# Moving 25 fills of a weight matrix from ScalarE's matching stage to SyncE's degree stage, with 258 weight additions ahead of the experts

## The chip, the cores and the metric

The kernel runs on one core of a Trainium2 chip. The metric is device time in microseconds (us) of one execution. A profile is one more execution, recorded by the hardware profiler; it has a time of its own.

The engines are named as in the profile: PE (TensorE; PEld is its weight load), DVE (VectorE), ACT (ScalarE), POOL (GpSimd), SP (SyncE). SPq, ACTq and POOLq are the parts that issue DMAs on an engine's behalf. The core has 16 DMA engines that serve every queue.

## The reference, cut to what matters

A network of four layers, each a graph convolution and a feed-forward part, on 3125 nodes of 256 features and 50000 edges that are sorted by destination:

```python
edge_index = jnp.stack([src, dst])
x = x + _L0_gnn_ref(_layernorm(x), edge_index, ...)      # attention over the edges, 4 heads
x = x + _L0_ffn_ref(_layernorm(x)[None], ...)[0]
x = x + _L1_gnn_ref(_layernorm(x), edge_index, ...)      # four GCN convolutions: needs counts
x = x + _L1_ffn_ref(_layernorm(x)[None], ...)[0]         # 16 experts, 2 for each node
x = x + _L2_gnn_ref(_layernorm(x), edge_index, edge_weight, ...)  # two weighted GCN blocks: needs weights
x = x + _L2_ffn_ref(_layernorm(x)[None], ...)[0]
x = x + _L3_gnn_ref(_layernorm(x), edge_index, edge_type_8, ...)
x = x + _L3_ffn_ref(_layernorm(x)[None], ...)[0]
```

What the change touches is how two dense matrices of 3125 x 3125 cells come about in DRAM, one row and one column for each node: `count_cells` says how many edges join two nodes (for layer 1), `weight_cells` what the weights of these edges sum to (for layer 2).

## The kernel before, in words

**The two matrices.** Both are first filled and then added to. `weight_cells` is filled in T = 25 blocks of 128 rows by `fill_weights`, one DMA each, 1562.5 KB, out of one prepared stripe in SBUF; fill 0 waits until the stripe is there (`striped`). Every fill counts into the semaphore `weights_filled`. The edges are worked through in 391 tiles of 128 (ET tiles with padding in groups of U). POOL adds a tile with one indirect DMA that accumulates in DRAM: `add_counts` (L504) into `count_cells`, `add_weight` (L1276) into `weight_cells`.

**POOL's program.** POOL runs a program of its own and takes no part in the barriers between the stages. `add_windows` issues the 391 count additions, in the order of the tiles, as soon as the matching has made the cells of a group of eight (`cells_ready`); then it waits for the landing of all, fetches a few heavy cells (`heavy.fetch`, L1016), and issues the weight additions 0 to BEFORE_EXPERTS − 1 = 283. The first of them waits for all 25 fills. Additions go in windows of WIN = 4 (`await_window`): a window starts when the one two before it has landed, and a part of the previous one that is read from data, so at most eight additions are in flight.

In layer 1's feed-forward part POOL waits for the list of expert rows, and then goes through 64 slots of experts: a gather of rows (L2767) eight ahead of the work, a scatter of results (L2778), and three weight additions in every four slots (L2781), 48 in all. Then it issues the rest (L2783), which is 391 − 284 − 48 = 59 additions, and waits for all to land.

**The stages of the other engines.** SP, ACT, PE and DVE go through stages (`stage`). At the end of each every one of the four drains, counts up `phase_done` and waits until all four have. So what an engine issues in a stage holds up the barrier until it is issued, though not until it has landed. The stages that matter here, in order:

- the *matching* (from about 65 to 339 us; `cells_and_degrees`, ahead of L1206): all four engines find for each edge its cell, its count and its weight, tile by tile. ACT compares tiles (`same.compare`) and, after every second group, issues one fill (L1206). One queue, ACT's, carries the fills.
- the *degree stage* (about 339 to 343 us; L1233): short work by PE, DVE and ACT on the degrees of the nodes. SP issues `next_load`, which is layer 0's load of X (L1456).
- *layer 0* (about 343 to 780 us): its first DVE instruction that reads XN (L1489) waits for `weights_filled` and for X.
- *layer 1's convolutions* (from 870 us): SP waits until all counts have landed (`clear_semaphores`, L1680) and the barrier passes that on to the others. The blocks of `count_cells` are loaded from here on.
- *layer 1's experts* (from about 1396 us): after the barrier behind the list. DVE's first step is a large addition (L2882); PE waits for POOL's gathers.
- *layer 2* (from about 1842 us): SP issues a few loads of parameters (L2325 to L2330), waits for the landing of all weight additions (L2336), and loads blocks of `weight_cells` (L2347, L2349).

POOL's tail is followed by the sorting of edges for layer 3 (L2288), and the layers 2 and 3 follow with no more count or weight additions.

Of the kernel before, what the change touches and what calls it, by code (L numbers as in the profile page):

```python
# [24 lines left out]
T = 25  # L25
# [6 lines left out]
U = 8  # L32
# [11 lines left out]
NT = ET // WIN  # L44
PARTS = 4
BLOCK_CELLS = 128 * N
BEFORE_EXPERTS = 284
HEADS, GROUPS = 8, 64
C4 = HEADS * GROUPS // 128
DIGITS = 5  # L50
# [16 lines left out]
def wide(a, p, k, n):  # L67

    return a.rearrange("p (a n) -> p a n", a=1).broadcast_to([p, k, n])
# [41 lines left out]
def bufs(nc, ctx, tag):  # L111
    def sb(name, shape, dt=F32):
        return ctx.enter_context(nc.sbuf_tensor(f"{tag}_{name}", shape, dt))

    def ps(name, shape, dt=F32):
        return ctx.enter_context(nc.psum_tensor(f"{tag}_{name}", shape, dt))

    def sem(name):
        return ctx.enter_context(nc.semaphore(f"{tag}_{name}"))

    return sb, ps, sem
# [387 lines left out]
def add_windows(nc, g, e):  # L509
# [11 lines left out]

    add_weights(nc, g, 0, BEFORE_EXPERTS)


def fill_weights(nc, g, act, e, j):

    if j == 0:
        act.wait_ge(e.striped, 1)
    act.dma_start(g.weight_cells[j * 128:(j + 1) * 128, :],
                  e.stripe[:, e.middle - j * P:e.middle - j * P + N]).then_inc(g.weights_filled, 16)  # L530
# [614 lines left out]
def cells_and_degrees(nc, g, e, others, prepare, next_load):  # L1145

    with ExitStack() as ctx:
        sb, ps, sem = bufs(nc, ctx, "deg")  # L1150
        iota = sb("iota", [128, 128], BF16)
        ohl = sb("ohl", [128, 2, U, 128], BF16)
        hots = sb("hots", [128, 2, U, PARTS, T], BF16)
        pdeg = ps("pdeg", [128, 512])
        hot_ready, hot_used, opened = (sem(m) for m in ("hot_ready", "hot_used", "opened"))
        same = Earlier(nc, g, e, ctx)
        norms = (RowNorm(nc, ctx, "dstn", g.XN, e.dst_gathered, e.all_dst, 4, 17, 1),
                 RowNorm(nc, ctx, "srcn", e.XS, e.rows_loaded, 32, 20, 33, 5))
        with stage(nc, g) as block:
            @block.sync  # L1160
            def _(sp):
                same.load(sp, others)

            @block.vector
            def _(dve):
                same.start(dve)
                nc.vector.tensor_copy(iota[:, :], g.iota[:, 0:128])
                dve.drain()
                for n in range(NW):
                    if n >= 2:  # L1170

                        dve.wait_ge(hot_used, n - 1)
                    cols = slice(n * U, (n + 1) * U)
                    nc.vector.tensor_tensor(ohl[:, n % 2], wide(iota[:, :], 128, U, 128), deep(e.qd[:, cols], 128, U, 128),
                                            ALU.is_equal)
                    nc.vector.tensor_tensor(hots[:, n % 2, :, 0, :], wide(iota[:, 0:T], 128, U, T),
                                            deep(e.rd[:, cols], 128, U, T), ALU.is_equal)
                    dve.drain()
                    for k in range(1, PARTS):
                        last = nc.vector.tensor_tensor(hots[:, n % 2, :, k, :], hots[:, n % 2, :, 0, :],  # L1180
                                                       e.value[:, cols, k:k + 1].broadcast_to([128, U, T]), ALU.mult)
                    last.then_inc(hot_ready, 1)
                    e.out.hots(dve, n)
                    if n >= 1:
                        same.close(dve, n - 1)
                    for norm in norms:
                        norm.step(dve, n)
                    if n == 6:
                        prepare(dve)
                dve.drain()  # L1190
                same.close(dve, NW - 1)
                dve.wait_ge(opened, 1)
                nc.vector.tensor_scalar(g.dinv1[0:P], pdeg[0:P, 0:T], 1.0, 1e-12, ALU.add, ALU.max)
                nc.vector.tensor_reduce(g.dinv2[0:P], pdeg[0:P, T:PARTS * T].rearrange("p (a t) -> p t a", t=T), AX, ALU.add)
                g.heavy.flags(dve, pdeg[0:P, 0:T], e.out.sums[0:P, 0:T])
                nc.vector.tensor_scalar(g.dinv2[0:P], g.dinv2[0:P], 1.0, None, ALU.add)

            @block.scalar
            def _(act):
                for k in range(ET):  # L1200
                    same.compare(act, k)
                    if k % U == U - 1:
                        for norm in norms:
                            norm.root(act, k // U)
                        if k // U % 2 == 0:
                            fill_weights(nc, g, act, e, k // U // 2)  # L1206

            @block.tensor
            def _(pe):

                pe.wait_ge(same.copied, 1)
                nothing = same.nothing
                nc.tensor.matmul(pdeg[:, 0:PARTS * T], nothing[:, :], nothing[:, 0:PARTS * T], start=True, stop=False)
                for k in range(ET + same.BEHIND):
                    if k < ET:
                        same.score(pe, k)
                    m = k - same.BEHIND
                    if m >= 0:
                        same.add(pe, m)
                    if m >= 0 and m % U == U - 1:  # L1220
                        n = m // U
                        pe.wait_ge(hot_ready, n + 1)
                        for u in range(U):
                            last = nc.tensor.matmul(pdeg[:, 0:PARTS * T], ohl[:, n % 2, u, :],
                                                    hots[:, n % 2, u].rearrange("p a t -> p (a t)"),
                                                    start=False, stop=False, skip_group_check=True)
                        last.then_inc(hot_used, 1)
                        e.out.add(pe, n)
                e.out.close(pe)
                nc.tensor.matmul(pdeg[:, 0:PARTS * T], nothing[:, :], nothing[:, 0:PARTS * T], start=False,  # L1230
                                 stop=True).then_inc(opened, 1)

        positive, d1, d2 = sb("positive", [128, T]), sem("d1"), sem("d2")  # L1233
        with stage(nc, g) as block:
            @block.sync
            def _(sp):
                next_load(sp)

            @block.tensor
            def _(pe):  # L1240
                g.heavy.sum_totals(pe, pdeg)

            @block.vector
            def _(dve):
                g.heavy.rank(dve)
                nc.vector.tensor_scalar(positive[0:P], g.dinv2[0:P], 0.0, None, ALU.is_gt)
                dve.drain()
                nc.vector.tensor_tensor(g.dinv2[0:P], g.dinv2[0:P], positive[0:P], ALU.mult)
                dve.drain()
                nc.vector.scalar_tensor_tensor(out=g.dinv2[0:P], in0=g.dinv2[0:P], scalar=1.0, in1=positive[0:P],  # L1250
                                               op0=ALU.add, op1=ALU.subtract).then_inc(d1, 1)
                dve.wait_ge(d2, 2)
                nc.vector.reciprocal(g.dinv1[0:P], g.dinv1[0:P])
                nc.vector.reciprocal(g.dinv2[0:P], g.dinv2[0:P])
                dve.drain()
                nc.vector.tensor_tensor(g.dinv2[0:P], g.dinv2[0:P], positive[0:P], ALU.mult)
                g.heavy.number(dve, pdeg)
                dve.wait_ge(g.counts_filled, 16 * ACT_FILLS)
                dve.wait_ge(g.counts_filled_too, 16 * (T - ACT_FILLS))

            @block.scalar
            def _(act):
                act.wait_ge(d1, 1)
                nc.scalar.activation(g.dinv1[0:P], g.dinv1[0:P], ACT.Sqrt).then_inc(d2, 1)
                nc.scalar.activation(g.dinv2[0:P], g.dinv2[0:P], ACT.Sqrt).then_inc(d2, 1)
# [14 lines left out]
def add_weights(nc, g, first, last):  # L1280


    @g.block.gpsimd
    def _(pool):
        for t in range(first, last):
            add_weight(nc, g, pool, t)
        if last == EC + 1:
            await_all(pool, g.weights_added)
# [1352 lines left out]
def layer1_ffn(nc, g, a):  # L2641
# [6 lines left out]
    with ExitStack() as ctx:  # L2648
# [95 lines left out]
        with ExitStack() as sub:  # L2744
# [20 lines left out]
            def _(pool):  # L2765
# [8 lines left out]
                for n in range(SLOTS):  # L2774
# [5 lines left out]
                    if n % 4:  # L2780
                        add_weight(nc, g, pool, BEFORE_EXPERTS + n // 4 * 3 + n % 4 - 1)  # L2781

            add_weights(nc, g, BEFORE_EXPERTS + SLOTS // 4 * 3, EC + 1)  # L2783

# [936 lines left out]
```

## Time and profile before

| what | value |
|---|---|
| median of 3 runs | 3716.07 us (3714.04 to 3721.13) |
| the profiled execution's time | 3711.06 us |
| its span, first to last instruction | 3709.3 us |
| mean granted TensorE clock | 0.826 of full speed |
| busy: PE / DVE / ACT / POOL | 2892.3 / 1730.2 / 917.4 / 2309.6 us |
| moved | 451.91 MB, mean 122 GB/s |

A row of a timeline has the start in us, the duration in us, the engine, the line of the kernel, the operation, what it writes and reads, and in brackets the idle time of the engine just before it with what ended it. "issue" means that the profile shows no event that the engine waited for. A row of a group has the count, the busy time in us, the mean of one in ns, and the idle time before all of them. A row of a DMA queue has packets, MB, and the time that the packets took as a share of 16 engines' time in the window. A row of a table by stretch has its bounds, its length, the busy time of each engine with the number of instructions, the granted clock, the busy share of the DMA engines, and GB/s.

### The profile page before, as it was taken

What the parts mean: (1) busy time and instruction counts of PE and PEld (TensorE: products, weight loads), DVE (VectorE), ACT (ScalarE), POOL (GpSimd) and SP (SyncE); (2) the same over time, 40 slices, a digit from 0 to 9 for tenths busy, and PEclk for the clock granted to TensorE, in tenths of its full rate; (3) what the DMA queues carried; (4) which work ended last, traced back from release to release, by engine and by line L of the source; (5) the groups of instructions that cost most, each with busy time, mean ns of one, the idle gap of its engine ahead of it and who ended that gap; (6) DMA issues with size and microseconds to landing.
All of it is one profiled execution on the core that took longest, in us unless ns stands there. A gap on an engine that the chain in (4) does not pass through costs nothing.

```text
span 3709.3 us, 57859 instructions
## 1 busy us (share of the span) xinstructions
PE 2892.3 (78%) x20290; PEld 2165.2 (58%) x20291; DVE 1730.2 (47%) x4547; ACT 917.4 (25%) x2203; POOL 2309.6 (62%) x1858
## 2 busy tenths in 40 slices
PE   4778446825999953992499999979998888885897
PEld 3456425625988953992388888865554433334565
DVE  7997765332776751113511122234444644444344
ACT  4665221123575411331401000012220000001121
POOL 5787888886888887778755556650021777771221
PEclk9767577767999956996699999989999756565899
DMA  8655222225686564887344643311224433337241
GB/s 321 191 145 142 1 1 13 9 1 137 150 218 149 118 129 104 240 231 168 57 148 156 214 160 125 138 52 39 72 87 134 148 104 104 104 104 176 78 139 65
DMA packets 294145, 451.91 MB, mean 122 GB/s; under 512 B 166628, under 2 KB 222731, under 8 KB 280160
## 3 DMA queue, kind: packets, MB, share of 16 engines
q1 hardware_dynamic: 129386, 298.54, 25.1%
q0 software_dynamic: 160032, 105.16, 17.6%
q10 hardware_dynamic: 4464, 44.80, 3.0%
q8 instruction: 153, 2.51, 0.3%
q14 instruction: 110, 0.90, 0.1%
HBM read 319.95 MB, written 127.88 MB: 121 GB/s over the span
## 4 chain that ended last, share of the span: by engine, by line
POOL 26%; PE 23%; issue 11%; DMA 5%; DVE 3%; SPq 1%; ACT 1%; DVEq 0%; POOLq 0%; ACTq 0%
POOL weight_cells L1276 8%; POOL slots_dram L2288 8%; POOL g3a_got L1326 8%; PE f2m_pR L3109 5%; PE f3e_pH L3544 3%; PE f2m_pR L3081 3%; PE f3e_pY L3553 3%; PE g_acc L2386 3%; DMA g3a_got<-relations,g3g_idx 2%; PE f2m_pO L3092 1%; PE f1e_pH L2830 1%; PE g3g_pp L1339 1%; PE f1e_pY L2853 1%; DMA slots_dram<-sort_rec,sort_row 1%; POOL f1e_xs L2767 1%
## 5 line engine op out<-in xcount | busy, mean ns | idle before, releaser
L504 POOL DMA_INDIRECT count_cells<-cells_count,added_row x391 | 642.1, 1642 | 163.0 <-issue 118.3
L1276 POOL DMA_INDIRECT weight_cells<-added_weight,added_row x391 | 639.2, 1635 | 138.0 <-issue 115.4
L2386 PE MATMUL g_acc<-g_H,g_blocks 125*125 125x256 f32 x2500 | 555.4, 381 | 10.9 <-DMA g_blocks<-weight_cells 10.9
L2288 POOL DMA_INDIRECT slots_dram<-sort_rec,sort_row x392 | 377.4, 963 | 269.8 <-DMA slots_dram<-sort_rec,sort_row 135.0
L2386 PEld LDWEIGHTS g_acc<-g_H,g_blocks 125*125 125x125 f32 x2500 | 467.2, 188 | 79.9 <-DMA g_columns<-in_L_gnn_ln_b 11.3
L1326 POOL DMA_INDIRECT g3a_got<-relations,g3g_idx x388 | 374.8, 966 | 192.7 <-issue 107.8
L1339 PE MATMUL g3g_pp<-g3a_got,g3g_hot 128*125 128x256 f32 x840 | 418.7, 617 | 93.2 <-DMA g3a_got<-relations,g3g_idx 72.1
L1339 PEld LDWEIGHTS g3g_pp<-g3a_got,g3g_hot 128*125 128x125 f32 x840 | 190.0, 274 | 322.1 <-DMA g3a_got<-relations,g3g_idx 302.3
L1368 DVE TENSOR_TENSOR X<-X,g3g_pp 125x256 f32 x420 | 176.8, 421 | 258.7 <-PE g3g_pp L1339 220.5
L1988 ACT CAST g_blocks<-g_blocks 128x3125 f16<-128x3125 uint16 x85 | 235.9, 2793 | 114.7 <-DMA g_blocks<-count_cells 114.6
L2453 DVE SCALAR_TENSOR_TENSOR g_tmp<-g_acc,dinv,g_b 125x256 f32<-125x256 f32 x50 | 24.2, 484 | 444.7 <-PE g_acc L2386 444.7
L3258 POOL DMA_INDIRECT g3a_got<-relations,g3a_first x32 | 30.3, 947 | 283.2 <-SPq L3043 273.7
L1101 ACT ACTIVATE X<-same_scores 128x128 bf16<-128x128 f32 (+3 forms) x392 | 166.3, 440 | 114.9 <-PE same_scores L1090 95.8
L1905 PE MATMUL g_acc<-parts,g_blocks 125*128 125x128 bf16 (+1 forms) x3750 | 172.1, 208 | 7.7 <-issue 4.4
L1905 PE MATMUL g_acc<-XN,g_blocks 125*128 125x64 bf16 (+1 forms) x3750 | 171.1, 207 | 7.9 <-issue 7.9
L3109 PE MATMUL f2m_pR<-f2m_w,f2m_tT 128*125 128x512 f32 x400 | 175.4, 593 | 1.1 <-ACT f2m_tT L3152 1.0
L1905 PEld LDWEIGHTS g_acc<-parts,g_blocks 125*128 125x128 f16 x3750 | 166.8, 99 | 11.6 <-issue 5.2
L1905 PEld LDWEIGHTS g_acc<-XN,g_blocks 125*128 125x128 f16 x3750 | 167.1, 99 | 10.8 <-issue 7.1
L2890 DVE TENSOR_TENSOR f1e_ys<-f1e_pY,f1e_b 128x256 f32<-128x256 f32 x64 | 27.2, 425 | 271.4 <-PE f1e_pY L2853 165.6
L1088 PE MATMUL same_scores<-edges_other,edges_own 128*128 128x128 bf16 (+3 forms) x392 | 141.0, 373 | 11.4 <-DMA edges_other<-digits_dram 11.4
L3521 POOL DMA_INDIRECT out_x<-f3e_ys,f_to x32 | 31.3, 980 | 184.9 <-DVE f3e_ys L3601 184.9
L3360 ACT COPY f3g_xT<-f3g_psT 128x250 f32<-128x250 f32 x25 | 9.2, 368 | 515.4 <-PE f3g_psT L3338 515.4
(772 smaller groups left out, 5380.8 us busy)
## 6 DMA issues: line engine op xcount, KB each, us to landing
g_blocks<-weight_cells SPq DMA_DIRECT2D x49, 1562.5 KB, 6.9
g_blocks<-count_cells SPq DMA_DIRECT2D x85, 781.2 KB, 5.4
weight_cells<-edges_stripe ACTq DMA_DIRECT2D x25, 1562.5 KB
f1e_w<-in_L_ffn_w SPq DMA_DIRECT2D x68, 512.0 KB, 5.3
relations<-f2m_ys SPq DMA_DIRECT2D x25, 896.0 KB
f_w<-in_L_ffn_w SPq DMA_DIRECT2D x16, 1024.0 KB, 8.5
count_cells<-edges_XT POOLq DMA_DIRECT2D x19, 781.2 KB, 31.8
relations<-zeros SPq DMA_DIRECT2D x10, 1000.0 KB
```

Source lines behind the costliest of these rows:

```text
L504: pool.indirect_dma_start(out=rows, out_offset=bass.IndirectOffsetOnAxis(ap=g.cell_row[:, t:t + 1], axis=0), in_=g.cell_count[:, t:t + 1], ...
L1088: nc.tensor.matmul(self.scores[:, k % self.SCORES, 0:n - lo + 128], own[:, j, n:n + 128], other[:, j, lo:n + 128], start=True, stop=False, ...
L1101: self.nc.scalar.activation(self.same[:, k % self.SAME, 0:n], self.scores[:, k % self.SCORES, 0:n], ACT.Relu, accum_out=self.found[:, k:k ...
L1276: pool.indirect_dma_start(out=rows, out_offset=bass.IndirectOffsetOnAxis(ap=g.cell_row[:, t:t + 1], axis=0), in_=g.cell_weight[:, t:t + 1] ...
L1326: pool.indirect_dma_start(out=got[:, j, :], out_offset=None, in_=table[:, :], in_offset=bass.IndirectOffsetOnAxis(ap=idx[:, n:n + 1], axis ...
L1339: last = nc.tensor.matmul(pp[0:P, n // 2 % BANKS, half], hot[:, j, :], got[:, j, :], start=True, stop=True)
L1368: nc.vector.tensor_tensor(part, part, pp[0:P, n // 2 % BANKS, half], ALU.add).then_inc(added if n % 2 else first_added, 1)
L1905: last = nc.tensor.matmul(acc[:, i % ACCS, 0:WIDTH[p]], blocks[0:P, place(p, j), t * P:t * P + 128], part(p, t, k), start=(t == 0 and k == ...
L1988: nc.scalar.copy(blocks[:, at, 0:N], counts[:, at, 0:N]).then_inc(halved, 1)
L2288: pool.indirect_dma_start(out=g.slots_dram[:, :], out_offset=bass.IndirectOffsetOnAxis(ap=self.row[:, c:c + 1], axis=0), in_=self.rec[:, c ...
L2386: last = nc.tensor.matmul(acc[0:P, i % 3, 0:D], blocks[0:P, i % BLOCKS, t * P:(t + 1) * P], H[p][0:P, t, :], start=(t == 0), stop=(t == T ...
L3109: last = nc.tensor.matmul(pR[0:P, chunk_place(n), :], tT[:, (t - 1) % 3, k, :], w[:, k, 2 * c:2 * c + 2, :].rearrange("p r n -> p (r n)"), ...
```

## The change

The fills are no longer issued by ACT during the matching, one for every two groups. All 25 are issued by SP in the degree stage, back to back, right behind its load of X. Their data, size, target and semaphore are the same. `fill_weights` is called with SP in the place of ACT, and the wait for `striped` is now SP's.

The constant BEFORE_EXPERTS goes from 284 to 258. With it POOL issues 258 weight additions ahead of the experts, 48 among them as before, and 85 behind them, in the place of 59.

```diff
-BEFORE_EXPERTS = 284
+BEFORE_EXPERTS = 258
...
                     if k % U == U - 1:
                         for norm in norms:
                             norm.root(act, k // U)
-                        if k // U % 2 == 0:
-                            fill_weights(nc, g, act, e, k // U // 2)
...
             @block.sync
             def _(sp):
                 next_load(sp)
+                for j in range(T):
+                    fill_weights(nc, g, sp, e, j)
```

## Rows read from the trace of the kernel before

**Rows 1.** The page: chain that ended last by engine, and the costliest group.
```profile
POOL 26%; PE 23%; issue 11%; DMA 5%; DVE 3%; SPq 1%; ACT 1%; DVEq 0%; POOLq 0%; ACTq 0%
...
L504 POOL DMA_INDIRECT count_cells<-cells_count,added_row x391 | 642.1, 1642 | 163.0 <-issue 118.3
```

**Rows 2.** Busy time by stretch: layer 0, the wait behind it, and ahead of the experts.
```profile
343.00:780.00 437.00, 281.71 (x1388) 216.22 (x1388) 257.91 (x675) 108.16 (x237) 361.58 (x231) 0.75 0.26 11
780.00:870.00 90.00, 0.00 (x0) 0.00 (x0) 0.00 (x0) 0.00 (x0) 71.33 (x47) 0.50 0.22 0
1396.00:1447.00 51.00, 0.00 (x0) 0.00 (x0) 6.37 (x1) 0.00 (x0) 43.37 (x26) 0.50 0.36 52
```

**Rows 3.** Timelines of POOL, DVE and SP where layer 1, experts and layer 2 start.
```profile
863.82 1.54 POOL L504 DMA_INDIRECT count_cells<-cells_count,added_row  x1 [0.30 <-issue]
...
870.54 0.08 DVE L2083 MEMSET g_blocks<- 128x30 f16 x1 [90.88 <-SPq L104]
...
1446.57 1.01 POOL L2767 DMA_INDIRECT f1e_xs<-table,f_node  x1 [0.31 <-issue]
...
1838.30 0.98 POOL L2288 DMA_INDIRECT slots_dram<-sort_rec,sort_row  x1 [6.01 <-issue]
...
1841.84 2.81 SPq L2347 DMA_DIRECT2D g_blocks<-weight_cells  x5
```

**Rows 4.** POOL's groups by line, in 65 to 339 us and in 340 to 480.
```profile
L504 POOL DMA_INDIRECT count_cells<-cells_count,added_row x113 | 206.4, 1826 | 70.8 <-issue 32.3 <-DMA count_cells<-cells_count,added_row 25.5 <-DVE added_row L1142 13.0
...
L504 POOL DMA_INDIRECT count_cells<-cells_count,added_row x73 | 113.0, 1548 | 29.7 <-issue 24.1 <-DMA count_cells<-cells_count,added_row 5.6
```

**Rows 5.** Instructions of the fill's line: shortest, median, longest in ns; first and last start.
```profile
L529 ACTq DMA_DIRECT2D weight_cells<-edges_stripe x25: 326/331/363, 69.4 to 334.8; - x25
```

**Rows 6.** Timeline of POOL beside the first fills.
```profile
89.86 2.37 POOL L504 DMA_INDIRECT count_cells<-cells_count,added_row  x1 [7.74 <-DMA count_cells<-cells_count,added_row]
...
114.42 1.54 POOL L504 DMA_INDIRECT count_cells<-cells_count,added_row  x1 [16.52 <-DMA count_cells<-cells_count,added_row]
```

**Rows 7.** Timelines of SP and POOL around the load of X.
```profile
339.25 0.84 SPq L1456 DMA_DIRECT2D X<-in_x  x2
...
358.06 1.54 POOL L504 DMA_INDIRECT count_cells<-cells_count,added_row  x1 [5.57 <-DMA count_cells<-cells_count,added_row]
```

**Rows 8.** DMA queues in 884 to 891 (two), 60 to 340 and 360 to 400.
```profile
q1 hardware_dynamic: 480, 2.67, 98.0%
q0 software_dynamic: 474, 0.00, 10.6%
...
q10 hardware_dynamic: 3600, 40.00, 35.1%
...
q0 software_dynamic: 3168, 0.01, 23.2%
```

**Rows 9.** Table by stretch: where loads fill the DMA engines.
```profile
15.00:45.00 30.00, 7.61 (x35) 7.14 (x36) 20.80 (x42) 16.60 (x17) 24.51 (x30) 1.00 1.02 404
...
1850.00:1856.00 6.00, 6.00 (x25) 5.05 (x24) 0.00 (x0) 0.00 (x0) 0.00 (x0) 0.86 1.01 426
```

**Rows 10.** Timeline of SP: DMA issues with its queue busy.
```profile
884.30 2.47 SPq L549 DMA_DIRECT2D sort_raw<-in_edge_type  x1
...
2001.22 5.27 SPq L2349 DMA_DIRECT2D g_blocks<-weight_cells  x1
```

**Rows 11.** Timeline of DVE: layer 0's first read of XN.
```profile
411.65 4.56 DVE L1489 TENSOR_REDUCE l0g_AL<-XN 125x100 f32<-125x2500 f32 x1 [0.40 <-PEq L104]
```

**Rows 12.** Timelines of POOL and DVE where the expert list is ready.
```profile
1393.04 1.54 POOL L1276 DMA_INDIRECT weight_cells<-added_weight,added_row  x1 [0.30 <-issue]
...
1394.93 0.20 DVE L2728 TENSOR_SCALAR f_node<-f1s_found 128x64 int32<-128x64 f32 x1
1395.54 6.83 DVE L2882 TENSOR_TENSOR X<-X,f_beta 125x6400 f32<-125x6400 f32 x1 [0.42 <-DVEq L104]
1396.73 7.05 POOL L1276 DMA_INDIRECT weight_cells<-added_weight,added_row  x1 [0.30 <-issue]
```

## The prediction

> **What bounds the kernel now.** I read the chain that ended last first: POOL has the largest share of it, 26%, ahead of PE's 23%; the costliest group tells what POOL does there, 391 count additions, 642.1 us busy [rows 1]. Where they are the limit is seen in the busy table by stretch. From 343 to 780 all engines work; from 780 to 870 PE, DVE and ACT are at 0.00 and only POOL adds counts: DVE sat 90.88 us before layer 1's first instruction at 870.54, while the last count addition began at 863.82 [rows 2, 3]. So layer 0 ends 90 us before POOL opens layer 1. The same is seen from 1396 to 1447: PE 0.00, ACT 0.00, and POOL still adds weights until its first expert gather at 1446.57 [rows 2, 3]. Behind the experts POOL has the last 59 additions, then waits 6.01 us until 1838.30, and SP issues layer 2's first block load at 1841.84 [rows 3]. From the first additions to there, one addition more or less on POOL is 1.85 us at the end: 1548 ns, and 0.30 us between two [rows 3, 4].
>
> **The change part by part.**
> *The fills leave the matching.* ACT issued 25 at 331 ns, 8.3 us, from 69.4 us on [rows 5]. ACT doesn't set that stage's end; DVE does. What can pay is POOL, whose additions land late beside a fill: it stood 7.74 us to 89.86 and 16.52 us to 114.42 [rows 6]. All its waits on landing between 65 and 339 sum to 25.5 us; the longer additions there (1826 ns against 1548 between 340 and 480) I put down to DVE's work beside them, and they stay [rows 4]. The second long gap also lies beside a load of X's rows that stays. Bounds 0 and 25.5; I take 6, most of the first gap, as only that has no second cause.
>
> *The fills arrive behind the X load.* SP issues X's load at 339.25 and the fills stand behind it in the same queue; it hinders POOL until 358.06, when an addition goes on that waited 5.57 us [rows 7]. So the fills begin near 355. How long do 25 last? In the matching they took 35.1% of 16 engines over 280 us, 98 us of all engines, for 40.00 MB [rows 8]. By rates: at 426 GB/s, a stretch of block loads, 94 us; at 404, a stretch of loads near the start, 99 us; in the stretch where additions stand beside loads (2.67 MB in 7 us, 381 GB/s) 105 us [rows 8, 9]. I take 104, near the last, since additions stand beside: 355 to 459.
>
> The Trainium skill ("DMA: Bandwidth & Descriptors", "Where 436 GB/s comes from") lets a core's memory limit, some 358 GB/s, bind transfers between HBM and SBUF; by it the fills would take 112 us and the sum be some 4 us higher. The 404 and 426 GB/s of [rows 9] are above that, and the measurement decides.
>
> *What they do to POOL.* From 884 to 891 SP's queue sent 480 packets and POOL's 474 [rows 8], while SP's issues were held up (2.47 us at 884.30 [rows 10]): I read it as two full queues served in turn, one packet each, whatever its size. A fill has 144 packets (3600 over 25), and an addition as many (3168 in 40 us, in which some 22 were issued, 40 over 1.85) [rows 8]. While fills are back to back, one addition then passes for each: one in 4.2 us instead of one in 1.85. In 104 us POOL would have issued 104/1.85 = 56. Now 25 land. The window code allows up to 8 in flight; if 6 more are in flight at the end, 25 are missing, 25 × 1.85 = 46 us. If the window waits leave POOL's queue empty a fifth of the time, 20 land and 36 are missing, 67 us. I take 31, between: 57 us. No row of before shows a burst this long; the nearest is X's load with its wait of 5.57 us [rows 7].
>
> *SP's program.* A DMA issue takes SP 2.47 us (884.30) with its queue busy, and 5.27 us (2001.22) behind a large write [rows 10]. SP reaches the degree stage's barrier only when all 25 are issued: at some 350 (no stall) to 459 (stalled for the whole burst), about 425 if it runs 8 fills ahead; before, the stage ended at 343. All four engines wait at that barrier, and SP's loads for layer 0 are queued behind the fills. Layer 0's 437 us (343 to 780) then end between 787 and 896. The 90 us ahead of 870 hide that up to 870, and as POOL itself comes some 51 us later, up to 921. Without a stall DVE waits for the fills ahead of its sum over XN (411.65 [rows 11]) until some 463, 51 us: covered too. I cost this at nothing; without POOL's delay the far end would cost 896 − 870 = 26 us.
>
> *258 instead of 284.* DVE's last step for the expert list is at 1394.93 and the next stage starts at 1395.54; POOL issued addition 258 (counted from 0) at 1393.04 and went on with 26, among them one of 7.05 us beside DVE's 6.83 us addition [rows 12]. With 258 the experts start some 44 us earlier. But the 26 are not gone: 48 of 391 lie among the experts, and the tail behind them grows from 59 to 85, which layer 2 waits for. What is won is SP's lateness: the last count addition's landing opened layer 1 some 5 us after its issue (863.82 + 1.54 to 870.54), so the last weight addition, whose follower starts at 1838.30 after 6.01 us, landed near 1837.3; SP came to its load 4.6 us later [rows 3]. With the experts 44 us earlier SP is there first and POOL alone decides: −4.6. POOL loses the wait from 1393.04 to some 1395.45: +2.4. Bounds −4.6 − 5.5 + 2.4 = −7.7 (the long addition's excess saved) and +2.4; I take −2.2.
>
> *Sum.* Against the profiled execution's own 3711.06 us (span 3709.3, 1.8 around it): −6 + 57 + 0 − 2 = +49, so 3760. That execution stands 5.0 us under the median of three; on the median, 3716.07 + 49 = 3765. This case's own range: 46 to 67 for POOL, 0 to 15 of relief (25.5 less a part of the gap that X's rows share), −7.7 to +2.4: 3716 + 46 − 15 − 7 = 3740 to 3716 + 67 + 2 = 3785.
>
> **The rivals.**
> *A. POOL isn't starved.* If an addition beside packed fills lands as beside single ones, 8 in flight cover it, and relief and 258 are left: 3716 − 6 − 2 = 3708; with all 25.5 us of relief 3688. For it: beside X's load POOL went on for some 13 us before its one wait [rows 7]. Against: 480 to 474 packets [rows 8].
> *B. The contention only moves.* If the fills cost POOL as much in the matching as here, the relief is as large as the loss: 3716 − 2 = 3714, no change. Against: all waits there are 25.5 us [rows 4], half of what the burst would cost.
> The Trainium skill (same page, "Issuing engines are not separate DMA queues") says that every issuer's DMAs run on the same 16 engines and interleave, so that another issuer saves only sequencer time; taken alone it gives B's 3714. The counts of [rows 8] agree with the interleaving.
> *C. Two additions pass per fill.* Then 50 of 56 land, 6 to 9 are missing, 11 to 17 us: 3716 + 11 − 8 = 3719 to 3725.
> *D. Half an addition per fill.* If an addition needs the turns of two fills, 13 land and 37 to 43 are missing, 68 to 80 us: 3776 to 3788, more if SP's loads for layer 0 suffer as well.
> *E. The stall surfaces.* POOL isn't starved but SP is stalled to 459: layer 0 ends at 896, and from the point where that passes POOL's gate at 870 the end moves: 3716 + 26 − 8 = 3734, slower.
>
> **How the numbers follow.** Main 0.68, A 0.10, B 0.08, C 0.06, D 0.05, E 0.03; the time is the main case's. Of the main case 0.65 lies in 3740 to 3785; with C, E, and parts of B and D the range 3712 to 3790 holds some 0.82. A measurement of this kernel tells 0.2%, 7.4 us, from no change. Faster: half of A and 0.01 of B, 0.06. Same: the other half of A, 0.07 of B, a third of C, 0.14. Slower: the rest, 0.80.
>
> **What would show it.** Right: additions between 355 and 460 some 4 us apart with waits on landing, some 30 fewer issued by 460; layer 1's first instruction near 921; the gap at 89.86 smaller; experts starting with the list, and 85 additions behind them; SP's issues of fills lasting some 4 us once its queue is full. Wrong: layer 1's first instruction at 870 or before (A, B), or opened by layer 0's end and not by POOL (E).

## The result, and the profile after

| what | before | after |
|---|---|---|
| median of 6 runs each | 3717.28 us (3706.98 to 3721.13) | 3763.59 us (3760.76 to 3767.65) |
| profiled execution's time | 3711.06 us | 3762.59 us (span 3760.8) |
| layer 1's first instruction | 870.54 | 922.10 |
| layer 2's first block load | 1841.84 | 1895.91 |

The ratio is 1.0128, with a 95% interval of 1.0113 to 1.0143: 46 us slower.

The groups of POOL by line, of after, in 65 to 339 us and in 340 to 480, answer to [rows 4]:

```profile
L504 POOL DMA_INDIRECT count_cells<-cells_count,added_row x117 | 214.6, 1834 | 66.8 <-issue 34.5 <-DVE added_row L1142 17.2 <-DMA count_cells<-cells_count,added_row 15.2
...
L504 POOL DMA_INDIRECT count_cells<-cells_count,added_row x43 | 66.9, 1556 | 74.8 <-DMA count_cells<-cells_count,added_row 63.9 <-issue 11.0
```

Without fills beside it POOL issues four additions more in the matching (117 for 113), although its first one came 3.0 us later (76.32 for 73.28), and its waits on landing fall by 10.3 us, from 25.5 to 15.2. Beside the burst it issues 30 fewer (43 for 73), and waits 63.9 us for landings instead of 5.6. That is 26 additions or 48 us of net delay at 480, with the 3 us of the later start in it.

What is left in the matching is nearly all one gap, in POOL's timeline of after:

```profile
108.58 1.66 POOL L504 DMA_INDIRECT count_cells<-cells_count,added_row  x1 [13.25 <-DMA count_cells<-cells_count,added_row]
```

It is the second gap of [rows 6], 16.52 us before, and it stays without any fill. The kernel shows why just this place is exposed: in `await_window` the windows 1 and 2 (`1 <= w <= 2`) wait until the whole window just issued has landed. So at additions 4 and 8, counted from 0, nothing runs ahead, and "at most eight in flight" holds only behind them. Before, all but 1.2 us of the 25.5 lay at these two places (7.74 and 16.52).

How the burst runs stands in the timelines of SP and POOL of after, and in the table of the DMA queues from 365 to 445, which is inside the burst:

```profile
342.37 0.77 SPq L1456 DMA_DIRECT2D X<-in_x  x2
343.19 77.36 SPq L529 DMA_DIRECT2D weight_cells<-edges_stripe  x25
```
```profile
381.14 1.54 POOL L504 DMA_INDIRECT count_cells<-cells_count,added_row  x1 [8.53 <-DMA count_cells<-cells_count,added_row]
382.98 1.54 POOL L504 DMA_INDIRECT count_cells<-cells_count,added_row  x1 [0.30 <-issue]
384.83 1.54 POOL L504 DMA_INDIRECT count_cells<-cells_count,added_row  x1 [0.30 <-issue]
386.68 1.54 POOL L504 DMA_INDIRECT count_cells<-cells_count,added_row  x1 [0.31 <-issue]
396.80 1.54 POOL L504 DMA_INDIRECT count_cells<-cells_count,added_row  x1 [8.58 <-DMA count_cells<-cells_count,added_row]
```
```profile
q1 hardware_dynamic: 2949, 32.71, 99.5%
q0 software_dynamic: 2947, 0.01, 5.8%
```

The two queues (q1 is SP's, q0 is POOL's) sent 2949 and 2947 packets, which I read as one of SP's and one of POOL's in turn. SP's carry 11 KB on average and fill 99.5% of the time; POOL's carry a few bytes each and fill 5.8%. POOL issues a window of four and then stands 8.5 us: it takes 15.66 us for four additions, 3.9 us each, where it needs 1.85. The burst moved 32.71 MB in these 80 us, which is 409 GB/s.

SP came free at 420.55 and layer 0 ended near 855, as DVE's wait ahead of layer 1 and the busy table by stretch of after show [rows 2, 3]:

```profile
922.10 0.08 DVE L2083 MEMSET g_blocks<- 128x30 f16 x1 [66.67 <-SPq L104]
```
```profile
422.00:856.00 434.00, 278.55 (x1385) 212.73 (x1383) 257.81 (x675) 107.80 (x237) 344.82 (x218) 0.76 0.30 36
856.00:922.00 66.00, 0.00 (x0) 0.00 (x0) 0.00 (x0) 0.00 (x0) 51.05 (x34) 0.50 0.22 0
```

Layer 0 ended near 780 before (870.54 − 90.88), so it ends 76 us later, and that is hidden: POOL still opens layer 1, 51.6 us later than before. From there on the delay stays: 54.1 us at layer 2's first load, 51.5 at the end of the span.

At the experts (timelines of DVE and POOL of after) the change did not do quite what its number was to do [rows 12]:

```profile
1443.46 0.20 DVE L2728 TENSOR_SCALAR f_node<-f1s_found 128x64 int32<-128x64 f32 x1
1444.07 6.83 DVE L2882 TENSOR_TENSOR X<-X,f_beta 125x6400 f32<-125x6400 f32 x1 [0.42 <-DVEq L104]
```
```profile
1445.27 7.04 POOL L1276 DMA_INDIRECT weight_cells<-added_weight,added_row  x1 [0.30 <-issue]
1452.62 1.01 POOL L2767 DMA_INDIRECT f1e_xs<-table,f_node  x1 [0.31 <-issue]
```

The list is ready 48.5 us later than before, layer 1 having taken 3 us less, and POOL's last addition ahead of the gathers now starts after the list and beside DVE's 6.83 us: the first gather comes 8.5 us behind the start of DVE's addition, not with it. Where the weights end, POOL's timeline of after has

```profile
1897.04 0.99 POOL L2288 DMA_INDIRECT slots_dram<-sort_rec,sort_row  x1 [5.24 <-issue]
```

SP's first load for layer 2, at 1895.91, is now 1.1 us ahead of this instruction; before, it was 3.5 us behind it [rows 3].

### The profile page after: what moved, and what is told of

Its sections match the earlier page's. It is cut to its first block, busy times and chain, and to the rows that moved or that the text cites. A ratio compares the mean times of both kernels' runs of the same rounds, so it can differ in the third digit from the quotient of the medians.

```text
span 3760.8 us, 57859 instructions
## 1 busy us (share of the span) xinstructions
PE 2886.2 (77%) x20290; PEld 2162.1 (57%) x20291; DVE 1727.7 (46%) x4547; ACT 916.0 (24%) x2203; POOL 2312.7 (61%) x1858
## 4 chain that ended last, share of the span: by engine, by line
POOL 29%; PE 25%; issue 12%; DMA 6%; DVE 1%; SPq 1%; ACT 1%; POOLq 0%; DVEq 0%; ACTq 0%
POOL weight_cells L1276 13%; POOL slots_dram L2288 8%; POOL g3a_got L1326 8%; PE f2m_pR L3109 5%; PE f3e_pH L3544 3%; PE f2m_pR L3081 3%; DMA weight_cells<-added_weight,added_row 3%; PE f3e_pY L3553 3%; PE f1e_pH L2830 3%; PE f1e_pY L2853 2%; PE g_acc L2386 2%; DMA g3a_got<-relations,g3g_idx 2%; PE f2m_pO L3092 1%; PE g3g_pp L1339 1%; DMA slots_dram<-sort_rec,sort_row 1%
```

## The experiments

All compare with the kernel before, run on the same chip: its medians were 3717.62 us for the first four, 3715.6 for the next four and 3717.97 for the last two.

**Each part alone.** First the fills alone, the changed kernel with

```diff
-BEFORE_EXPERTS = 258
+BEFORE_EXPERTS = 284
```

> The fills moved, 284 weight additions ahead of the experts as before. My theory (the burst starves POOL, 258 is worth some 2 us): layer 1 starts within 2 us of the changed kernel's 922.1, the expert list is ready near 1443 and the first gather comes some 48 us later, near 1497; the time is 2 us above the changed kernel, about 3766. Rival (258 is what costs, or it costs a part): the time comes back towards 3717 by that part. Rival (258 gives nothing, as the 26 additions only change places): equal to the changed kernel within 1 us, 3763 to 3764.

Measured: 3762.04 us, ratio 1.0127 (1.0112 to 1.0141), 4 us under my forecast. Layer 1 starts at 913.77, 8.3 us ahead of the changed kernel and not within 2; the first gather comes at 1492.7. Up to layer 1 the two kernels are the same, so this is a difference between two executions; 6.7 us of it stand at the first addition already (69.66 for 76.32).

Then 258 alone, the kernel before with

```diff
-BEFORE_EXPERTS = 284
+BEFORE_EXPERTS = 258
```

> 258 additions ahead of the experts, the fills in the matching as before. My theory: layer 1 at 870 as before, the experts begin near 1403 instead of 1447, the tail has 85 additions, layer 2's first load comes 2 us earlier than 1841.84, time 3715. Rival (starting the experts early is worth its 44 us): about 3673. Rival (what the changed kernel's layer 2 shows, 54.1 us late where layer 1 was 51.6 late, is a cost of 258): 2 to 3 us slower, 3720.

Measured: 3715.99 us, ratio 0.9988 (0.9978 to 0.9998). In its profile layer 1 starts at 876.91 and not at 870, though nothing ahead of it was changed, and layer 2's first load comes at 1851.98: counted from layer 1, 3.8 us later than before and not 2 earlier. Differences of some 8 us between single profiles at layer 1 therefore prove nothing. Here POOL does wait for the list (timeline of POOL):

```profile
1403.25 1.01 POOL L2767 DMA_INDIRECT f1e_xs<-table,f_node  x1 [4.53 <-DVEq L104]
```

So the whole loss is the fills'. Counted from layer 1's first instruction, the first gather comes 49.7 us earlier with 258 where the fills stay, and 48.4 earlier where they are moved. The time moves by 1.6 us to either side: 1.6 below before, 1.6 above the fills alone (3763.59 against 3762.04). The 26 additions only change places; the sign of what is left isn't settled.

**Another issuer.** ScalarE issues the burst in the same stage:

```diff
                 next_load(sp)
-                for j in range(T):
-                    fill_weights(nc, g, sp, e, j)
...
                 nc.scalar.activation(g.dinv2[0:P], g.dinv2[0:P], ACT.Sqrt).then_inc(d2, 1)
+                for j in range(T):
+                    fill_weights(nc, g, act, e, j)
```

> The changed kernel, but ScalarE issues the 25 fills at the end of its part of the degree stage, on its own queue, and SP only the load of X. My theory (the place and the density decide, not the issuer): POOL is starved as in the changed kernel, one addition in 3.9 us, layer 1 at 918 to 925, time 3760 to 3768; with a queue of their own the fills may start beside the load of X, some us earlier. Rival (SP's blocked sequencer or its queue is what costs): layer 1 at 870 and time about 3715.

Measured: 3763.89 us, ratio 1.0131 (1.0116 to 1.0146), layer 1 at 916.07, 2 us ahead of my span; again four additions take some 15.7 us. Which of the two engines issues the burst makes no difference to the time.

**Shorter packets.** The changed kernel's fills in two column halves, then in four quarters. The waits for `weights_filled` count FILL_PARTS times as far.

```diff
-    act.dma_start(g.weight_cells[j * 128:(j + 1) * 128, :],
-                  e.stripe[:, e.middle - j * P:e.middle - j * P + N]).then_inc(g.weights_filled, 16)
+    at = e.middle - j * P
+    for p in range(FILL_PARTS):
+        lo, hi = p * N // FILL_PARTS, (p + 1) * N // FILL_PARTS
+        act.dma_start(g.weight_cells[j * 128:(j + 1) * 128, lo:hi],
+                      e.stripe[:, at + lo:at + hi]).then_inc(g.weights_filled, 16)
```

> The changed kernel with each fill cut into two DMAs of half the columns: the same bytes, 50 DMAs, packets of 6.25 KB instead of 12.5. My theory (the queues are served in turn by packet, so what counts is the length of one packet): an addition passes in about 2 us instead of 3.9, POOL loses at most 3 to 6 additions in the burst instead of 32, layer 1 starts at 866 to 875, time 3709 to 3716. Rival (bytes or DMA load in flight slow the additions): burst and loss as in the changed kernel, layer 1 near 922, time about 3764.

Measured: 3722.45 us, ratio 1.0011 (0.9999 to 1.0022). The same bytes, and 41 of 46 us are gone. POOL's timeline and the queues from 365 to 445 of the halves:

```profile
388.34 1.54 POOL L505 DMA_INDIRECT count_cells<-cells_count,added_row  x1 [1.25 <-DMA count_cells<-cells_count,added_row]
...
396.69 1.54 POOL L505 DMA_INDIRECT count_cells<-cells_count,added_row  x1 [1.27 <-DMA count_cells<-cells_count,added_row]
```
```profile
q1 hardware_dynamic: 5557, 30.89, 98.9%
q0 software_dynamic: 5526, 0.01, 10.8%
```

Both queues send nearly twice the packets, again in turn, and four additions take 8.35 us instead of 15.66. So with the bytes unchanged, the length of the other queue's packets sets POOL's pace. The time came out 6 us above my span; the timelines of SP, POOL and DVE bear on it:

```profile
343.30 98.49 SPq L533 DMA_DIRECT2D weight_cells<-edges_stripe  x50
```
```profile
882.25 1.01 POOL L1020 DMA_INDIRECT heavy_cell<-count_cells,heavy_index  x1 [5.53 <-issue]
```
```profile
882.10 0.08 DVE L2087 MEMSET g_blocks<- 128x30 f16 x1 [2.40 <-SPq L105]
```

POOL still opens layer 1, and it still stood 25.9 us in waits between 340 and 480 (5.6 before), 9.96 of them ahead of 363.49, beside the load of X and the first fills, and some 1.2 in each window after it. SP is blocked 21 us longer (98.49 for 77.36), so layer 0 now ends only 2.4 us ahead of layer 1's start: a faster POOL could have gained no more than that.

> The changed kernel with each fill cut into four DMAs of a quarter of the columns (100 DMAs, packets of 3.1 KB). My theory: an addition now passes in about 1.1 us, less than POOL needs to issue one, so POOL stands only beside the load of X (some 10 us) and its counts would have landed near 872 to 880; but SP stays blocked on its issues until about 450, layer 0 ends near 890, and now that end opens layer 1 with no idle time of DVE ahead of it, at 888 to 896: time 3725 to 3740, slower than with halves. Rival (POOL alone decides, SP's stall is covered): layer 1 at 875, time 3710 to 3718.

Measured: 3740.7 us, ratio 1.0057 (1.0042 to 1.0073), 0.7 us above my span. POOL is hardly held up inside the burst any more: its queue sends 6185 packets from 365 to 445, about 43 additions in 80 us, which is its pace of 1.85.

```profile
q1 hardware_dynamic: 10725, 29.80, 100.2%
q0 software_dynamic: 6185, 0.01, 12.1%
```

What decides now is the stall of rival E of the prediction (timelines of SP, POOL and DVE of the quarters).

```profile
338.76 117.70 SPq L533 DMA_DIRECT2D weight_cells<-edges_stripe  x100
```
```profile
864.63 1.01 POOL L1020 DMA_INDIRECT heavy_cell<-count_cells,heavy_index  x1 [5.23 <-issue]
```
```profile
894.85 0.08 DVE L2087 MEMSET g_blocks<- 128x30 f16 x1 [0.83 <-SPq L105]
```

The counts have landed by 864.63, 30 us before layer 1 starts; DVE stood for 0.83 us only. Layer 0's end opens it.

**Two queues.** SP issues the even fills, ScalarE the odd ones, and the first of each waits for `striped`:

```diff
-                for j in range(T):
+                for j in range(0, T, 2):
                     fill_weights(nc, g, sp, e, j)
...
                 nc.scalar.activation(g.dinv2[0:P], g.dinv2[0:P], ACT.Sqrt).then_inc(d2, 1)
+                for j in range(1, T, 2):
+                    fill_weights(nc, g, act, e, j)
```

> The changed kernel with the even fills issued by SP and the odd ones by ScalarE, both in the degree stage: the same bytes and packets, in two queues. My theory (the queues take turns): POOL's queue gets one turn in three, an addition passes in about 7.8 us, four in 31 instead of 15.6; some 13 land in the burst of about 104 us, 11 fewer than in the changed kernel, layer 1 at 935 to 945, time 3778 to 3788. Rival (the load of the DMA engines, not the number of queues, sets an addition's time): 15.6 us for four as before, time about 3764; or less, as two issuers shorten the start.

Measured: 3783.47 us, ratio 1.0182 (1.0167 to 1.0198), layer 1 at 935.27. The queues from 365 to 445 (q10 is ScalarE's), and POOL's timeline at the starts of two windows, where the profile names no releaser:

```profile
q1 hardware_dynamic: 1566, 17.40, 53.1%
q10 hardware_dynamic: 1421, 15.76, 46.5%
q0 software_dynamic: 1679, 0.00, 3.3%
```
```profile
397.47 1.54 POOL L504 DMA_INDIRECT count_cells<-cells_count,added_row  x1 [23.61 <-issue]
...
429.67 1.54 POOL L504 DMA_INDIRECT count_cells<-cells_count,added_row  x1 [25.12 <-issue]
```

Three queues send about a third of the packets each. Four additions take 32.2 us, twice the 15.66, with the same bytes in the same time (33.16 MB for 32.71): of every round, two turns now go to long packets instead of one. The DMA engines are no busier than in the changed kernel (99.6% for 99.5%), so their load doesn't explain the difference, and the number of turns does.

**How long a burst is.** The kernel before, with five bursts of five in the matching:

```diff
-                        if k // U % 2 == 0:
-                            fill_weights(nc, g, act, e, k // U // 2)
+                        if k // U % 10 == 0:
+                            for j in range(k // U // 2, k // U // 2 + 5):
+                                fill_weights(nc, g, act, e, j)
```

> The kernel before (284, ScalarE in the matching) with the fills in five bursts of five instead of 25 single ones: the same packets from the same queue in the same stage. My theory (up to 8 additions in flight bridge a single fill of 4 us, and what isn't bridged is lost): a burst of 20 us outlasts them, POOL loses 1 to 5 us in each, 5 to 25 us in all; layer 1 at 875 to 895, time 3722 to 3742. Rival (a fill costs POOL the same alone or in a burst): 3717, layer 1 at 870 to 876.

Measured: 3745.68 us, ratio 1.0082 (1.0066 to 1.0097), some 4 us over my span. POOL's group from 65 to 339 us:

```profile
L504 POOL DMA_INDIRECT count_cells<-cells_count,added_row x101 | 182.9, 1811 | 97.7 <-DMA count_cells<-cells_count,added_row 51.2 <-issue 28.9 <-DVE added_row L1142 17.6
```

The same fills from the same queue in the same stage cost 51.2 us of waits in place of 25.5. Behind the first two windows, where additions run ahead, it is 25.5 us in place of 1.2. There a single fill is bridged by the additions in flight; five in a row aren't.

**Versions that might beat both.** Quarters in the old place, with 258 (the split above, FILL_PARTS = 4, in ScalarE's matching):

> The kernel before with each of ScalarE's 25 fills cut into four DMAs of a quarter of the columns, and with 258: short packets and the old place. My theory: the part of POOL's waits in the matching that the fills cause (four additions, 7.4 us, between the kernel before and the changed one) goes in most part, 258 gives 2 us: 3708 to 3714; ScalarE issues 75 DMAs more, 25 us of its time, which the matching hides because DVE sets its pace. Rival (ScalarE's issue time or the waits at the load of rows decide): 3716 to 3720.

Measured: 3713.92 us, ratio 0.9993 (0.9984 to 1.0002): not told from before. Waits on landing fall from 25.5 to 21.9 us. Whether ScalarE's 75 more issues were hidden is not shown. From 65 to 339 us ScalarE stands 55.4 us for "issue" ahead of its comparisons, before 0.5; and X's load, at the stage's end, is issued 271.3 us after the first addition (347.8 less 76.5), before 266.0 (339.25 less 73.3). But in the run with 258 alone, whose matching is that of before, it is 271.7.

The load of X has longer packets than a fill: before, it took 154 packets for 3.20 MB between 339 and 357, as a partition's 25 rows lie in one piece of 25 KB. XS, the same rows in the matching (issued at 89.46), is loaded alike. In the kernel before, with 258, both were cut into five, and the waits for them count five times as far; of X:

```diff
-            for lo, hi in STRIPS:
-                sp.dma_start(g.X[lo:hi], e.x_dram.rearrange("(p t) d -> p t d", p=P)[lo:hi]).then_inc(e.x_loaded, 16)
+            for t in range(0, T, T // ROW_PARTS):
+                for lo, hi in STRIPS:
+                    sp.dma_start(g.X[lo:hi, t:t + T // ROW_PARTS],
+                                 e.x_dram.rearrange("(p t) d -> p t d", p=P)[lo:hi, t:t + T // ROW_PARTS]).then_inc(e.x_loaded, 16)
```

> The kernel before, with 258, and the two loads of X's rows (XS in the matching, X in the degree stage) each cut into five pieces of 5 rows for each partition: 10 DMAs instead of 2, packets of 5 KB instead of 25 KB, the same bytes. My theory (a packet of the other queue is what an addition's packet waits for): the wait of 5.6 us beside X goes and most of the 16.5 us beside XS, POOL is 7 to 10 additions further by 480 us, layer 1 starts at 852 to 860, time 3697 to 3706. Rival (the bytes of these loads, 3.2 MB or some 8 us each, hold POOL up whatever their packets): layer 1 at 868 to 875, time 3712 to 3718.

Measured: 3709.82 us, ratio 0.9979 (0.9970 to 0.9988), 4 us above my span, and POOL was 3 additions further by 480 (189 for 186), not 7 to 10. Half of the theory held. The queues from 350 to 356, while X is loaded, again send in turn:

```profile
q1 hardware_dynamic: 370, 1.58, 98.7%
q0 software_dynamic: 369, 0.00, 9.7%
```

The wait beside X falls from 5.57 to 1.45 us. The one beside XS stays, 14.86 us for 16.52 [rows 6], so the length of XS's packets isn't what makes it; nor are the fills, as it was 13.25 us in the changed kernel. It stands at window 2, where the code lets no addition run ahead; why a landing takes that long there (the bytes of XS, as the rival has it, or the small loads beside it) is open.

With short rows, 258 and the fills in halves besides, FILL_PARTS = 2 in ScalarE's matching:

> As the kernel with short row loads, and ScalarE's 25 fills in the matching cut into two halves of the columns each (50 DMAs, packets of 6.25 KB). My theory: what the fills still cost POOL in the matching, up to 7.4 us, goes for the larger part; 2 to 6 us faster than with short row loads alone, 3692 to 3703. Rival (single fills are bridged by the 8 additions in flight, once XS no longer blocks): equal within 2 us.

Measured: 3703.9 us, ratio 0.9958 (0.9944 to 0.9973): 14 us faster than before and 60 less than the changed kernel, the fastest version here, though 0.9 us above my span. It is 6 us faster than with short rows alone (3709.82 to 3703.9), as much as was expected of the fills in halves. That they did it by sparing POOL waits is not shown: its waits on landing from 65 to 339 us are 22.6 us here and 20.4 there.

## The prediction by its steps, and why it came out

The forecast was 3765, the measurement 3763.59.

- *POOL starved one for one*: 31 additions, 57 us, were forecast; 30 fewer were issued from 340 to 480, 30 × 1.85 = 56 us. The 31 was a value between bounds of 25 and 36, so that it came out to one addition is in part luck; one addition for each fill was the mechanism. The packet counts, the halves and the two queues show the turns themselves. Rival A (not starved) fell on the 63.9 us of waits, C and D on 3.9 us for each addition.
- *The burst*: forecast 355 to 459 at 384 GB/s; SP's last issue ended at 420.55, POOL's last long wait at 459.76, 409 GB/s inside. The Trainium skill's limit of some 358 GB/s ("DMA: Bandwidth & Descriptors", "Where 436 GB/s comes from") did not bind here. The prediction let the 112 us that it worked out from this limit raise the sum by some 4 us; by its own count of 25 additions landed in the burst however long, 8 us more of burst cost 8 us.
- *Relief in the matching*: 6 us forecast, 10.3 us of waits measured (7.4 as 4 additions more, and the 3.0 of the later start). The reason I gave for the size is borne out in the main: the first gap is down from 7.74 to 1.59 us, while the second, which had another cause, still stands at 13.25 of 16.52. The 3.3 us that it lost were not in the 6. What the prediction did not see is that both gaps stand where the code lets nothing run ahead.
- *SP's stall hidden*: forecast to 425 and an end of layer 0 near 862; measured 420.55 and some 855. Its price without POOL's delay, 26 us in rival E, is near what the quarters show: layer 1 at 894.85, 24 us late.
- *258*: −2.2 forecast. SP's lateness (−4.6) did go: its load moved from 3.5 us behind POOL's next instruction to 1.1 ahead of it. POOL's wait for the list (+2.4) did not come in the changed kernel: a 7.04 us addition stood there. POOL's own way, from the fetch of the heavy cells (870.71 and 922.25) to that next instruction, grew by 7.2 us, from 967.6 to 974.8; but the fills alone, with 284, have 972.5. Layer 2's first load comes 54.1 us late where layer 1 was 51.6 late, so 2.5 us were lost and not 2.2 won. The step that failed is the one by which POOL would reach the gathers ahead of the list; its size was small, as the two pairs of runs have it (1.6 us either way), and its sign is open.
- *Rival B* (the contention only moves) fell on the bursts of five: how the fills are spaced decides, not how many there are. The Trainium skill's "Issuing engines are not separate DMA queues" (same page) holds for the issuer, 3763.89 from ScalarE against 3763.59 from SP; but this change moved the transfers in time as well, and that was its whole effect.

The forecast of the sum is closer than its parts deserve: the profiled executions of before and after differ by 3 us at the first addition already (73.3 and 76.3), the relief was some 4 us short, and 258 is unresolved by 2 or so. One execution's 51.5 us at the end and the medians' 46 differ by 5 us as well.

## What to carry to other kernels

In this kernel a stream of small DMAs on one queue was slowed by the length of the other queues' packets and the number of these queues, not by their bytes or their issuer. While its queue is full, count one packet of the stream for one of each busy queue, and multiply by the time of the long packet. Spread long-packet transfers so that each is shorter than what the stream has in flight, or cut their rows; and where the issuing engine blocks, see which barrier waits for it. Look where the code lets nothing run ahead, as at windows 1 and 2 here: a transfer beside such a place isn't bridged by other work. Where one engine is the path through several stages, look at what a moved transfer does to that engine in the stage it moves to.

## What the runs showed of the hardware that was not expected

- The turns are exact enough to forecast with: 2949 to 2947 packets with packets of 11 KB, 5557 to 5526 with half of that, and near a third each with three queues. The Trainium skill ("DMA: Bandwidth & Descriptors", "Queues, rings and completion order") says that each DMA engine goes round the queues that have work, packet by packet; the counts agree.
- Short packets cost the issuer: the 25 fills took SP 77.36 us to issue whole, 98.49 in halves and 117.70 in quarters, for the same bytes. A queue that holds a number of packets, not of bytes, would do this; it was not tried by itself.
